# Score banks for the last heads' transposes, one remainder instruction for two tiles, and holes refilled in a four-layer graph network

**Profile.** One profiled execution on the slowest core, in us unless ns is written; L12 is line 12 of the kernel. 1 busy time (PEld: TensorE's weight loads), 2 busy tenths in 40 slices (PEclk: granted clock), 3 DMA queues, 4 the chain that ended last, 5 costly groups with the idle time before them and its releaser, 6 DMA issues. The chain is left out here.

```text
span 521.4 us, 7906 instructions; the slowest of 8 cores (518.4 to 521.4 us)
## 1 busy us (share of the span) xinstructions
PE 481.5 (92%) x2824; PEld 391.9 (75%) x2824; DVE 346.7 (66%) x779; ACT 340.1 (65%) x708; POOL 267.0 (51%) x285
## 2 busy tenths in 40 slices
PE   8979879998889999979999999999999999689895
PEld 7757666877767778757988888888788877567674
DVE  4885699778988886885457454552454565978853
ACT  2798857695799985998364564554434444668973
POOL 3576448452965642567754633517253345546460
PEclk9999998999999999999999999999999999989999
DMA  8202101000000000060150000000000120000011
GB/s 199 44 21 42 41 20 22 0 2 1 1 1 0 2 1 1 6 198 3 39 142 0 1 1 1 0 1 0 1 1 1 23 59 0 11 0 1 3 40 41
DMA packets 12727, 12.70 MB, mean 24 GB/s; under 512 B 1680, under 2 KB 11024, under 8 KB 12688
## 3 DMA queue, kind: packets, MB, share of 16 engines
q1 hardware_dynamic: 12688, 12.20, 9.2%
HBM read 11.14 MB, written 1.05 MB: 23 GB/s over the span
## 5 line engine op out<-in xcount | busy, mean ns | idle before, releaser
L572 POOL TENSOR_SCALAR L_probs<-L_probs,L_row_recip 128x512 f32<-128x512 f32 x128 | 87.2, 695 | 98.5 <-DVE L_row_recip L899 98.0
L696 ACT ACTIVATE L_probs<-L_probs,L_row_shift 128x512 f32<-128x512 f32 x128 | 91.6, 717 | 43.3 <-DVE L_row_shift L890 43.3
L906 DVE TENSOR_TENSOR L_pT<-L_pT_ps,L_pT 128x512 fp32r<-128x512 f32 x126 | 83.1, 684 | 13.7 <-ACT L_pT L711 12.7
L1186 PE MATMUL L_pT_ps<-ident,L_probs 128*128 128x128 f32 x504 | 73.3, 284 | 19.5 <-DVE L_pT L906 16.3
L1186 PEld LDWEIGHTS L_pT_ps<-ident,L_probs 128*128 128x128 f32 x504 | 55.7, 143 | 41.5 <-DVE L_pT L906 20.4
L1878 POOL TENSOR_TENSOR L_a<-L_a_full,L_a 128x512 fp32r<-128x512 f32 x32 | 41.5, 1300 | 85.6 <-ACT L_a_full L1913 85.5
L890 DVE CUSTOM_DVE_ANT_0 L_probs<-L_scores_ps,L_mask 128x512 f32<-128x512 f32 x128 | 80.7, 684 | 6.9 <-PE L_scores_ps L1159 6.9
L1210 PE MATMUL L_oT_ps<-L_pT,L_v_sb 128*128 128x512 f32 x248 | 74.1, 421 | 1.5 <-ACT L_oT_part L680 1.4
L711 ACT ACTIVATE L_pT<-L_pT_ps 128x512 fp32r<-128x512 f32 x126 | 71.2, 596 | 4.4 <-PE L_pT_ps L1186 3.7
L1910 ACT ACTIVATE L_a<-L_a_full 128x512 fp32r<-128x512 f32 x32 | 20.2, 632 | 59.9 <-DVE L_a_full L1985 59.8
L1159 PE MATMUL L_scores_ps<-L_kT,L_qT 64*128 64x512 f32 x384 | 53.9, 410 | 4.0 <-DVE L_row_shift L890 1.5
(11 more groups left out here) (182 smaller groups left out, 848.8 us busy)
## 6 DMA issues: line engine op xcount, KB each, us to landing
L_first_stage<-L_qkv SPq DMA_DIRECT2D x6, 256.0 KB, 4.9
L_later_stage<-L_qkv SPq DMA_DIRECT2D x12, 128.0 KB, 2.7
L_w_stage<-L_W_cols SPq DMA_DIRECT2D x2, 512.0 KB, 5.9
L_attn_stage<-L_attn_t SPq DMA_DIRECT2D x4, 256.0 KB, 4.9
L_mix_stage<-L_A_w_t SPq DMA_DIRECT2D x4, 256.0 KB, 5.2
out<-res SPq DMA_DIRECT2D x4, 256.0 KB, 2.5
res<-x SPq DMA_DIRECT2D x4, 128.0 KB, 3.2
adj_sb<-adj SPq DMA_DIRECT2D x2, 256.0 KB, 7.8
```

Of the source, the lines that this page charges most:

```text
L572: nc.gpsimd.tensor_scalar(part, part, row_recip[:, h % 4, q:q + 1], 1.0, ALU.mult, ALU.mult,).then_inc(probs_ready, 1)
L696: nc.scalar.activation(part, part, ACT.Exp, bias=row_shift[:, h % 4, q:q + 1], scale=-1.0, accum_out=row_sum[:, h % 4, q:q + 1],).then_inc ...
L906: nc.vector.tensor_tensor(pT[LO][:, i % RING], pT_bank(h, t), exact(pT[HI][:, i % RING]), ALU.subtract).then_inc(pT_lo, 1)
L1186: mm = nc.tensor.transpose(pT_bank(h, t)[:, q * P:(q + 1) * P], probs[:, h % 4, q, t * P:(t + 1) * P], ident[:])
```

**Starting point.**

| | before |
|---|---|
| time, median of 3 | 523.49 us |
| time of the profiled execution | 523.16 us |
| its span, slowest core | 521.4 us |
| PE, DVE, ACT, POOL busy | 92%, 66%, 65%, 51% |
| DVE and ACT busy, 20 to 40 us | 18.10 and 18.02 of 20 us |
| DVE busy, 60 to 80 us | 17.81 of 20 us |
| PE busy, 76 to 78 us | 0.39 of 2 us |
| granted clock, 78 to 80, 80 to 82, 82 to 84 us | 0.71, 0.50, 0.93 |
| PE busy, 200 to 220 us | 19.91 of 20 us |
| PE waits on DVE L906, 215 to 245 and 480 to 522 us | 3.3 and 1.6 us |

**Reference program.**

```python
h = jnp.maximum(_layernorm(x), 0.0)
x = x + attention(h, adj, heads=4)            # L0: x is (16, 512, 256), 64 columns a head
h = jnp.maximum(_layernorm(x), 0.0)
x = x + graph_transformer(h, adj, heads=8)    # L1: normalises h again, with gamma and beta
h = jnp.maximum(_layernorm(x), 0.0)
x = x + gated_layer(h, adj, heads=4)          # L2: tanh(where(adj, scores, 0)), gate by sigmoid
h = jnp.maximum(_layernorm(x), 0.0)
x = x + attention(h, adj, heads=4)            # L3

# one attention head
scores = jnp.where(mask, (q @ k.T) * scale, neg)
out = softmax(scores) @ v                     # then all heads @ Wo + bias
```

**Patch.** Fewer dummy transposes at the start (26, 6 and 4 for 32, 16 and 8). In slot 7 the 16 dummies ahead of the scores become 8 behind the scores and 12 ahead of the third transpose. L1's first batch has its centring on GpSimd and its affine step on ScalarE, as the second had. The third and fourth remainders of every head are one instruction of 1024 columns over two banks. The last two heads of each attention stage have their third and fourth transposes in banks of the scores. Some reciprocals come earlier, and the second mask of the last stage one slot later.

```diff
--- before.py
+++ after.py
@@ -122,7 +122,7 @@
     OT_RING = max(PAIRS_OF) + 1
     LATER_PIECES, LATER_QKV = 16, 12
     EMPTY = (2, 0)
-    WARM_UP, REFILL = (32, 16, 8), 16
+    WARM_UP, REFILL = (26, 6, 4), 16
 
 
     def layer_of(n):
@@ -134,7 +134,7 @@
 
     def relaxed(n):
 
-        return own_norm(n) and n > BATCHES
+        return own_norm(n)
 
     def own_through(n):
         return sum(own_norm(m) for m in range(n + 1))
@@ -159,7 +159,8 @@
     if not sources:
         H_AT[1] = 1
 
-    REFILL_AT = {SLOT[START[BATCHES - 1]] + 1, SLOT[START[BATCHES]] - 1} if later else set()
+    REFILL_AT = {SLOT[START[BATCHES]] - 1} if later else set()
+    FILL_AT = {SLOT[START[BATCHES - 1]] + 1} if later else set()
     COPY_EARLY = {s for s in H_AT if sources and H_AT[s] == BATCHES}
     H_SLOT = {n: s for s, n in H_AT.items()}
     KQ_FIRST = {n: s + (1 if sources else 0) for n, s in H_SLOT.items()}
@@ -337,12 +338,20 @@
     def bank(chunk):
         return (pT_ps[:, 0], pT_ps[:, 1], rows_ps[:], oT_ps[:], scores_ps[:, 0], scores_ps[:, 2], None, scores_ps[:, 3])[bank_of(chunk)]
 
+    def roomy(h):
+
+        return h >= HEADS_ALL - 2
+
     def at_the_end(h):
 
         return out is not None and h == HEADS_ALL - 1
 
     def pT_bank(h, t):
-        return scores_ps[:, t - BANKS] if at_the_end(h) and t >= BANKS else pT_ps[:, t % BANKS]
+        return scores_ps[:, t - (0 if out is None else BANKS)] if roomy(h) and t >= BANKS else pT_ps[:, t % BANKS]
+
+    def pT_banks(h):
+
+        return scores_ps[:, 2 if out is None else 0:][:, 0:2] if roomy(h) else pT_ps[:]
 
     def oT_bank(h):
         return rows_ps if at_the_end(h) else oT_ps
@@ -583,7 +592,7 @@
             now, ahead, done = head_at(s), head_at(s + 2), pair_done(s, follow is not None and s == LAST - 1)
             if done is not None:
                 output_sum(pool, nc.gpsimd, done)
-            if s in NORM_AT and relaxed(NORM_AT[s]):
+            if s in NORM_AT and own_norm(NORM_AT[s]):
                 centre(NORM_AT[s], pool, nc.gpsimd)
             if ahead is not None:
                 normalise(ahead // 2, ahead % 2, 0)
@@ -595,7 +604,7 @@
                 reciprocal_root(1)
             if ahead is not None:
                 normalise(ahead // 2, ahead % 2, 1)
-            if s == 0 and before:
+            if s == 1 and before:
                 first_mask(1)
             if s in NORM_AT:
                 reciprocal_root(NORM_AT[s])
@@ -824,9 +833,6 @@
 
 
 
-            if not relaxed(n):
-                centre(n, dve, nc.vector)
-
             dve.wait_ge(centred, own_through(n))
             norm_means(n, 1, normed_x)
 
@@ -906,6 +912,14 @@
                 nc.vector.tensor_tensor(pT[LO][:, i % RING], pT_bank(h, t), exact(pT[HI][:, i % RING]),
                                         ALU.subtract).then_inc(pT_lo, 1)
 
+        def pT_rest_two(h):
+            if h is not None:
+
+                dve.wait_ge(pT_hi, RT * h + RT)
+                i = RT * h + 2
+                nc.vector.tensor_tensor(pT[LO][:, i % RING:i % RING + 2], pT_banks(h), exact(pT[HI][:, i % RING:i % RING + 2]),
+                                        ALU.subtract).then_inc(pT_lo, 2)
+
         def slot(s, follow):
             head, ahead = head_at(s), head_at(s + 2)
             norm, done = NORM_AT.get(s), pair_done(s, True)
@@ -924,7 +938,7 @@
 
             if ahead is not None and not late:
                 next_masks()
-            if s == 0 and sources:
+            if s == 0:
                 recip(0, 1, 1)
             if done is not None:
                 output_lo(dve, nc.vector, done)
@@ -951,8 +965,7 @@
                 follow.dve(dve, 2 * (s - FOLLOW))
             if norm is not None and own_norm(norm):
                 norm_again(norm)
-            pT_rest(head, 2)
-            pT_rest(head, 3)
+            pT_rest_two(head)
             if ahead is not None and late:
                 next_masks()
                 for a in range(2):
@@ -989,10 +1002,9 @@
             elif step == 4:
                 for n in range(4):
                     mask_scores(0, 1, n)
+                recip(0, 1, 0)
                 for chunk in STEPS[5]:
                     front(chunk)
-                for a in range(2):
-                    recip(0, 1, a)
             else:
                 for n in range(4):
                     mask_scores(0, 0, n)
@@ -1009,10 +1021,10 @@
                     front(chunk)
                 begin(3)
                 norm_last(1)
+                for a in range(2):
+                    recip(0, 0, a)
                 for chunk in BEFORE[5:6]:
                     front(chunk)
-                for a in range(2):
-                    recip(0, 0, a)
                 for n in range(4):
                     mask_scores(0, 1, n)
                 recip(0, 1, 0)
@@ -1129,6 +1141,9 @@
             if bank_before(chunk):
 
                 pe.wait_ge(front_read, bank_before(chunk))
+            if chunk[0] == "y" and chunk[1] == ALL_BATCHES - 1 and out is None:
+
+                pe.wait_ge(pT_lo, RT * HEADS_ALL)
             FRONTS[chunk[0]](chunk).then_inc(front_done, 1)
 
         def scores(j, group, s=-2):
@@ -1162,7 +1177,7 @@
                         if n == 2:
                             mm.then_inc(scores_done, 1)
 
-        def transpose(h, t):
+        def transpose(h, t, s):
             if h is None:
                 return
             if t == 0:
@@ -1172,13 +1187,18 @@
 
                     pe.wait_ge(front_read, through("v", 0, 0))
             i = RT * h + t
-            if at_the_end(h) and t >= BANKS:
+            if roomy(h) and t >= BANKS:
 
                 pe.wait_ge(masked, 4 * HEADS_ALL)
-                pe.wait_ge(front_read, bank_read(KEY_BANK, LAST))
+                pe.wait_ge(front_read, bank_read(VALUE_BANK if out is None else KEY_BANK, s))
                 if i >= RING:
 
                     pe.wait_ge(oT_done, (i - RING) // RT)
+            if roomy(h - 1):
+
+                pe.wait_ge(pT_lo, i - RT + 1)
+            elif roomy(h) and t >= BANKS:
+                pass
             elif i >= BANKS:
 
                 pe.wait_ge(pT_lo, i - BANKS + 1)
@@ -1220,13 +1240,17 @@
                 keep_busy(rows_ps, REFILL)
             own_first = before and s - 1 in H_AT
             if own_first:
-                transpose(head, 0)
-                transpose(head, 1)
+                transpose(head, 0, s)
+                transpose(head, 1, s)
             if ahead is not None and s not in LATE_SCORES:
                 scores(ahead // 2, ahead % 2, s)
+            if s in FILL_AT:
+
+                pe.wait_ge(front_read, bank_read(OWN_BANK, s))
+                keep_busy(rows_ps, 8)
             if not own_first:
-                transpose(head, 0)
-                transpose(head, 1)
+                transpose(head, 0, s)
+                transpose(head, 1, s)
             if s == 1 and before:
 
                 before.rows_added(pe, BATCHES - 1)
@@ -1240,8 +1264,10 @@
                 follow.pe(pe, 2 * (s - FOLLOW))
             if out is not None and s == LAST - 2:
                 first_of_two()
-            transpose(head, 2)
-            transpose(head, 3)
+            if s in FILL_AT:
+                keep_busy(rows_ps, 12)
+            transpose(head, 2, s)
+            transpose(head, 3, s)
             times_values(last_head, 2)
             times_values(last_head, 3)
             if s in LATE_SCORES:
```

**After the run.** The kernel needs nearly the same time, 0.18% more.

Twenty runs after gave a median of 524.15 us against 523.09 us in twenty runs before on the same chip, a ratio of 1.0018 with a 95% interval of 1.0011 to 1.0024: 0.2% slower, where 0.9% faster was forecast. In some executions of any kernel the cores of one die are granted a lower clock and the time is some per cent longer; the medians here count them, the ratios and intervals leave them out. The profiled execution after has a span of 522.0 us.

The account below looks back on a forecast made before the run. VectorE and ScalarE were taken to bound the opening and layer change, TensorE nearly full elsewhere. Terms 1.2 + 1.5 + 0.8 + 0.5 + 1.0 + 0.5 - 0.7 = 4.8 us gave 519.0 us, 8 in 10 between 515.5 and 522.3.

Parts of the forecast that it names:

- The step that failed: Joint remainder instruction: saves under 0.1 us each, frees first bank some 0.6 us later, mostly hidden; 0.7 us loss.
- The way to the other side that was named: Late bank holds up each of 32 heads 0.3 us, TensorE at half clock 2 us more: about 526 us.
- The opening: Kernel start: with 36 dummies real transposes start near 8.5, not 10.47 us; about 1.2 us reach the first projections.
- The change of layer: Near 60 to 90 us: gains of 1.46 us from centring, 0.8 us from affine steps, 0.5 us from the clock.
- The opening of the last stage: Before the last layer: earlier reciprocals gain 0.5 us.
- The banks of the last heads: Transposes waiting for remainders, 3.3 us between 215 and 245 us, 1.6 us in the last 42: 1 us gain.

**Why the forecast of 519.0 us failed.**

**The main cause.** The joint instruction for the third and fourth remainders starts later than the first of the two instructions that it replaces, because it needs both high parts, and ScalarE makes the second of them 0.48 us after the first (two copies span 1.08 us, one takes 0.60 us). In the plain slot VectorE idled 0.88 us before it in place of 0.32 us, and the instruction gave back only 0.07 us (1.22 us for 1.29 us). In the plain slots VectorE and ScalarE form a closed loop: masks, exponentials, copies of the high parts, remainders, and the masks of the next head right behind them. A start that is late by 0.5 us is thus paid once per head: slots of 7.48 us became 7.98 us. With the two instructions put back and all else of the change kept, the kernel took 517.28 us; with the change as it is, 524.15 us. With only the wait for both high parts kept, ahead of two separate instructions, it took 524.51 us, with steps of 7.96 us. So it is in the main the wait, and neither the width of the instruction nor the late return of a bank. Over the 15 steps from head 8 to head 23, means of eight cores, the change lost 3.7 us (131.8 against 128.05 us), the wait alone 3.4 us, the late return alone 0.45 us.

**The step that failed.** The forecast said that the joint instruction "frees its first bank some 0.6 us later, mostly hidden by 1.66 us of score matmuls", and counted 0.7 us for the whole kernel. It looked at the end of the instruction and at the transposes that wait for a bank. There it was about right: with early starts and the two banks given back together the kernel took 518.00 us, 0.7 us above the one with early starts and each bank given back by itself. It never looked at the start of the instruction, nor at what stands behind it in VectorE's own order. The term of 0.7 us was 6.9 us.

**The way to the other side that was named** was that the bank given back late holds up each of 32 heads by 0.3 us and that TensorE, with fewer dummies, falls to the half clock once more for 2 us. It was put at 526 us, near the 524.15 us measured. But its own terms, 32 times 0.3 us and 2 us on top of some 518.3 us that the other terms give, add up to about 530 us, and neither is what happened. The late return cost 0.7 us in all. The opening went on with TensorE at its full rate (six 512-column matmuls of the first queries in 1.54 us, before in 1.53 us, granted clock 1.00 from 6 to 18 us). The clock did fall once more elsewhere, at the end of the first stage: on four of the eight cores after it was 0.50 to 0.60 from 236 to 238 us, and nowhere near there before. On these four the stretch from head 23 to head 24 took 213.0 or 213.1 us, on the others 212.7 us, so it cost some 0.3 us. The number was near by chance.

**The opening: right in kind, a third to a half in size.** With 36 dummy transposes for 56 the first real one started at 8.48 us and not at 10.47 us, and the first mask at 16.91 us and not at 17.96 us, 1.05 us earlier, where 1.2 us were forecast. But the first mask moves from execution to execution. On the longest core of each profiled one it started at 16.91, 17.37, 17.54 and 17.55 us with 36 dummies (mean 17.34) and at 17.56, 17.96 and 18.21 us with 56 (mean 17.91), 0.6 us later. Over all their cores the means are 17.25 us (32 cores, 16.54 to 19.11) and 17.62 us (24 cores, 16.81 to 18.21), so 0.4 to 0.6 us is the better size, and the two groups overlap.

**The change of layer: smaller than forecast.** With centring on GpSimd and the affine step on ScalarE the step to the next head fell from 10.12 to 8.55 us. The forecast had 1.46 us for the centring, 0.8 us for the affine steps and 0.5 us for the clock. The measured 1.5 us has the size of the first term, though the centring wasn't moved by itself. With two remainder instructions put back the next step, where the affine steps lie, was 17.12 us, as before (17.13 us), so they show no gain. The clock did stay up there (1.00 from 78 to 84 us, before 0.71, 0.50 and 0.93), and that was worth nothing: before, it fell on four of the eight cores only, and all eight took 10.11 or 10.12 us for the step to head 7 and 17.12 to 17.15 us for the next.

**The opening of the last stage: far larger than forecast.** 0.5 us were counted, for the earlier reciprocals. The step to head 26, in which they lie, fell from 4.25 to 3.37 us (0.9 us), and stayed at 4.25 us when the mask alone was moved; the reciprocals weren't moved alone. The moved mask was not counted at all. Alone, on the kernel before, it gained 1.6 us (521.15 against 522.79 us): GpSimd's two mask instructions (2.11 us) had run beside four row steps of VectorE and stretched them from 1.65 to 3.08 us, TensorE had waited for them (1.0 us in two waits), and on five of eight cores its granted clock then fell, on the slowest to 0.64 in one 4 us window.

The Trainium skill, SBUF — State Buffer, section "Who interferes with whom", says that a one-input VectorE instruction in a mode with two ports and a GpSimd instruction can't run together, since the pair of ports is locked for a whole instruction. The trace agrees in kind: one of the four row steps took 1123 ns, about the time of one mask instruction (two took 2.11 us), and the shortest 397 ns. The four took 3.08 us, less than the 3.76 us of row steps and masks one after the other. No row names the mode in which the row steps ran.

**The banks of the last heads: no gain to be seen.** 1 us was counted. From the first mask of the last head to the end of the span it took 29.5 us before (521.4 less 491.94) and 28.4 us with the change and the joint instruction undone (515.5 less 487.07) on the longest cores, but that is the choice of the core. Over all eight the mean was 29.1 us before (28.9 to 29.6) and 29.1 us with them (28.4 to 29.5). At the end of the first stage, the other place of the term, the stretch from head 23 to head 24 was 212.4 us before (212.0 to 212.7) and 212.2 us with them (212.1 to 212.4). So at most 0.2 us can be seen, within the spread of the cores. The banks weren't run by themselves.

**The rest of the sum was right by luck.** Without the joint instruction the forecast's terms add up to 5.5 us, and 6.0 us were measured (4.3 to 6.8 us). But the opening, the change of layer and the banks gave some 2 us for 5 us counted, and the opening of the last stage, with a mask that wasn't counted, made up for it with some 3 us for 0.5 us.

The Trainium skill, PSUM — Partial Sum Buffer, section "PSUM bank collisions raise a hardware error", has ScalarE and VectorE barred from one bank at the same time. By that rule an instruction over two banks has to wait for ScalarE's last copy out of either; no run here shows a collision. Here the data ask for the same wait, since the remainder is taken from the high part; a joint instruction without it wasn't tried.

**What to carry to other kernels.**

When two instructions are made one, compare the start and not only the length: the joint one starts when the last of its inputs is there, and everything behind it in its engine's order moves with it. If the engine is on a loop with another one, that delay is paid at each turn (0.5 us here in every plain slot), while the saved overhead was 0.07 us. A merge may be worth trying where both inputs are ready well before, or where the engine has nothing urgent behind it; no run here tried that.

Compare all cores of a profiled execution before a few tenths are put down to a change. The longest core is not always the same one, and its opening and its end differed here by 1 us and more from those of its neighbours, while the 15 steps from head 8 to head 23 together agreed within 0.2 us on the cores of each execution.

**What the runs showed that was not expected.**

A GpSimd instruction that nobody waits for can hold up VectorE. Two mask instructions, 2.11 us together, nearly doubled the time of four row steps on VectorE, from 1.65 to 3.08 us, on all eight cores. On five cores TensorE fell to a lower granted clock behind them (0.59 to 0.69 from 460 to 464 us), on three it stayed at 1.00. The same kernel, stretched in the same way, thus ran with two clocks on one chip. Moving the masks one slot gained more than several changes that were made for speed.

An engine that the page shows as 92% busy didn't set the pace of the plain slots on its own. In the slots of 7.5 us before, TensorE was busy for 27.5 of 28 us (157 to 185 us), ScalarE for 26.3 and VectorE for 23.1 us. A delay of 0.5 us in the loop of the two less busy engines still lengthened each slot in full.
